# Queueing the first two LSTM units' gate products into the last graph rounds, with the bias row's product moved ahead and round 0 reordered

**Profiler page.** The page is one execution under the profiler, slowest core; times in us unless marked ns, Lnnn a source line. Parts: engine busy times, 40 slices in busy tenths (PEclk is TensorE's granted clock), DMA queues, the critical chain, the costliest instruction groups (busy, mean ns, idle before and its releaser), DMA issues. The chain is left out here.

```text
span 571.2 us, 12647 instructions
## 1 busy us (share of the span) xinstructions
PE 537.5 (94%) x3719; PEld 437.3 (77%) x3719; DVE 449.4 (79%) x1271; ACT 440.1 (77%) x1089; POOL 324.1 (57%) x376
## 2 busy tenths in 40 slices
PE   7899996988999999999999999899999999999983
PEld 7799995755777789888877777777877877777761
DVE  2567773888777877777765788799999999999982
ACT  2677775888666676675856655699999999999992
POOL 2554541466544442423422567658888888888646
PEclk9999999999999999999999999999999999999998
DMA  7900000000000000000000000001111111111101
GB/s 203 288 4 2 1 1 1 1 1 1 1 0 0 1 1 2 1 0 1 0 2 0 1 9 10 29 21 38 48 46 37 37 55 37 37 46 46 49 21 37
DMA packets 18727, 15.91 MB, mean 28 GB/s; under 512 B 1248, under 2 KB 16000, under 8 KB 18688
## 3 DMA queue, kind: packets, MB, share of 16 engines
q1 hardware_dynamic: 18048, 15.14, 8.9%
q10 hardware_dynamic: 640, 0.28, 0.2%
HBM read 7.03 MB, written 4.19 MB: 20 GB/s over the span
## 5 line engine op out<-in xcount | busy, mean ns | idle before, releaser
L998 ACT ACTIVATE prob<-prob,neg_max 128x256 f32<-128x256 f32 x256 | 141.8, 592 | 0.1
L500 ACT ACTIVATE gate<-bank,bias_half 128x512 f32<-128x512 f32 (+2 forms) x164 | 108.0, 673 | 11.1 <-DVE hid L621 8.3
L666 PE MATMUL bank<-h_hi,w_hi 128*128 128x512 f32 (+2 forms) x230 | 92.6, 403 | 6.8 <-ACT gate L500 4.2
L386 POOL TENSOR_TENSOR ax_lo<-hid,ax_hi 128x512 fp32r<-128x512 f32 (+2 forms) x32 | 48.1, 1503 | 87.4 <-DVE ax_hi L625 87.4
L1049 DVE CUSTOM_DVE_ANT_0 prob<-bank,masked 128x256 f32<-128x256 f32 x256 | 91.5, 414 | 3.3 <-PE bank L1128 3.3
L667 PE MATMUL bank<-h_lo,w_hi 128*128 128x512 f32 (+2 forms) x230 | 91.0, 396 | 0.0
L668 PE MATMUL bank<-h_hi,w_lo 128*128 128x512 f32 (+2 forms) x230 | 90.9, 395 | 0.0
L386 POOL TENSOR_TENSOR h_lo<-hid,h_hi 128x512 fp32r<-128x512 f32 (+2 forms) x34 | 54.1, 1592 | 62.3 <-DVE h_hi L625 62.3
L621 DVE SCALAR_TENSOR_TENSOR hid<-gate,h1b 128x512 f32<-128x512 f32 (+2 forms) x66 | 54.6, 828 | 41.5 <-ACT h1b L507 21.0
L507 ACT ACTIVATE h1b<-cell 128x512 f32<-128x512 f32 (+2 forms) x66 | 39.7, 614 | 60.0 <-DVE cell L611 47.2
L998 ACT ACTIVATION_READ_ACCUMULATOR prob<-prob,neg_max 128x1 f32 x256 | 73.1, 285 | 0.0
(11 more groups left out here) (131 smaller groups left out, 1278.5 us busy)
## 6 DMA issues: line engine op xcount, KB each, us to landing
adj_nat<-res SPq DMA_DIRECT2D x32, 128.0 KB, 2.0
out_dram<-result SPq DMA_DIRECT2D x32, 128.0 KB, 1.8
res<-in_x_dram SPq DMA_DIRECT2D x1, 512.0 KB, 7.3
adj_nat<-in_adj_dram SPq DMA_DIRECT2D x1, 256.0 KB, 3.2
res<-in_x_dram SPq DMA_DIRECT2D x1, 256.0 KB, 5.5
wqkv<-in_L_gnn_W_dram SPq DMA_DIRECT2D x1, 192.0 KB, 8.8
graph_rows<-in_L_gnn_Wg_dram ACTq DMA_DIRECT2D x2, 64.0 KB, 4.9
graph_rows<-in_L_gnn_bg_dram ACTq DMA_DIRECT2D x2, 64.0 KB, 6.1
```

The costliest lines, as they stand in the source:

```text
L386: pool.tensor_tensor(dst, full, hi.bitcast(F32), ALU.subtract).then_inc(lo_done[slot], 1)
L500: act.activation(gate[:, slot, g, w], bank[:, bank_of(p, seq, slot, g), w], ACT.Tanh, bias=b, scale=1.0 if g == 2 else 0.5).then_inc(gate_ ...
L666: pe.matmul(out_ap, lhs_hi, rhs_hi, start=start, stop=False)
L998: ins = act.activation(p, p, ACT.Exp, scale=-1.0, bias=neg_max[:, slot, col:col + 1], accum_out=prob_sum[:, slot, col:col + 1])
```

**Timings so far.**

| what | before |
|---|---|
| median of three runs | 573.48 us |
| profiled execution | 572.98 us, span 571.2 us |
| TensorE (PE) busy | 537.5 us (94%) |
| VectorE (DVE) busy | 449.4 us (79%) |
| ScalarE (ACT) busy | 440.1 us (77%) |
| GpSimd (POOL) busy | 324.1 us (57%) |
| `graph_rows<-in_L_gnn_bg_dram`, 2 transfers of 64.0 KB | 6.1 us from issue to landing |

**Reference program.**

```python
h = relu(einsum('ts,bsh->bth', adj, x @ Wg0 + bg0))
h = relu(einsum('ts,bsh->bth', adj, h @ Wg1 + bg1))
for p in range(1, 5):                       # windows of p tokens
    nw = T // p
    wins = h[:, :nw * p, :].reshape(B * nw, p, H)
    last = _lstm_last(Wih[p-1], Whh[p-1], bih[p-1], bhh[p-1], wins)   # gates i, f, g, o
    h = h.at[:, arange(nw) * p + (p - 1), :].set(last.reshape(B, nw, H))
x = layernorm(x + h)
x = layernorm(x + attention(x, W, adj))     # 4 heads, masked by adj, per batch
```

**Change tried.** The products of unit 0's gates g and i go in front of the second weight's product in round 15, those of gate o behind layer 2 of that round; unit 1's three gates come behind the last round, each with only the wait for its own bank. They are left out of the LSTM loop. In the head the product of the bias row goes ahead of adj*x of unit 0, into another bank, with VectorE's copy ahead of the split of Wg0, and four of ten filler products are dropped. In round 0 layer 1 of unit 1 goes ahead of the second weight's product of unit 0.

```diff
 (VectorE, head)
+                dve.wait_ge(bg0_ps, 1)
+                dve.tensor_copy(bg0_adj[:], bank[:, PSUM_HW, 0:T]).then_inc(bg0_made, 1)
+                dve.wait_ge(bg0_made, 1)
+                dve.wait_ge(bg_loaded, 32)
+
                 dve.wait_ge(wg0_loaded, 16)
                 dve.tensor_copy(wg0_hi[:], wg0[:]).then_inc(wg0_made, 1)
...
-                    if isinstance(r, int) and r == -1:
-                        dve.wait_ge(bg0_ps, 1)
-                        dve.tensor_copy(bg0_adj[:], bank[:, 7, 0:T]).then_inc(bg0_made, 1)
-                        dve.wait_ge(bg0_made, 1)
-                        dve.wait_ge(bg_loaded, 32)
 (TensorE)
-                keep_busy(10)
+                keep_busy(6)
+                pe.wait_ge(adjT_made, 1)
+                pe.wait_ge(bg_loaded, 32)
+                for s in range(C):
+                    last = pe.matmul(bank[:, PSUM_HW, 0:T], bg0_rows[:], adjT[:, s, :], start=(s == 0),
+                                     stop=(s == C - 1))
+                last.then_inc(bg0_ps, 1)
                 pe.wait_ge(adjT_made, 2)
...
+                def first_gate(unit, g):
+
+                    cols = slice(g * P, (g + 1) * P)
+                    product3(cut(bank[:, unit * GATES + g], 1, unit), w_hi[:, 0, 0, cols], w_lo[:, 0, 0, cols],
+                             tokens(h_hi, 1, unit, 0), tokens(h_lo, 1, unit, 0)).then_inc(pre_done[unit], 1)
+
                 def graph_round(r, slot):
                     nxt = 1 - slot
                     if there(r + 1) and r != 0:
                         adj_x(r + 1, nxt)
+                    if r == 0:
+                        layer1(1, 1)
+                    if r == UNITS - 1:
+
+                        pe.wait_ge(s_hh, UNITS // 2)
+                        pe.wait_ge(s_hl, UNITS // 2)
+                        pe.wait_ge(w_lo_made, 1)
+                        pe.wait_ge(s_h1b, UNITS - 1)
+                        first_gate(0, 2)
+                        pe.wait_ge(s_axl, UNITS - 1)
+                        first_gate(0, 0)
                     if there(r):
                         weight2(r, slot)
                     if there(r - 1):
                         layer2(r - 1, nxt)
-                    if there(r + 1):
+                    if there(r + 1) and r != 0:
                         layer1(r + 1, nxt)
+                    if r == UNITS - 1:
+                        pe.wait_ge(s_h1b, UNITS)
+                        first_gate(0, 3)
...
                 layer1(0, 0)
 
-                pe.wait_ge(bg_loaded, 32)
-                for s in range(C):
-                    last = pe.matmul(bank[:, 7, 0:T], bg0_rows[:], adjT[:, s, :], start=(s == 0), stop=(s == C - 1))
-                last.then_inc(bg0_ps, 1)
                 pe.wait_ge(bg0_made, 1)
                 pe.wait_ge(wg1_loaded, 16)
                 graph_rounds(pe, graph_round)
 
-                pe.wait_ge(s_axl, UNITS)
-                pe.wait_ge(s_h1b, UNITS)
+
+                pe.wait_ge(s_hl, UNITS - 1)
+                first_gate(1, 2)
                 pe.wait_ge(s_hw, UNITS)
-
+                first_gate(1, 0)
                 pe.wait_ge(s_hh, UNITS)
                 pe.wait_ge(s_hl, UNITS)
+                first_gate(1, 3)
+
+                pe.wait_ge(s_axl, UNITS)
...
                 def gate_products(p, seq, slot, t):
+                    if (p, seq) == (1, 0):
+                        return
```

**Effect.** About level: a run takes 0.41% less time than it did.

The changed kernel takes 570.53 us, the median of 7 executions (569.82 to 572.98), against 573.69 us (572.34 to 573.98) for the kernel before. The ratio is 0.9959, 95% interval 0.9944 to 0.9975: 2.4 us faster by the ratio (0.0041 of 573.69), 3.2 us by the medians.

A forecast was written before the change was run, and what follows sets the result against it. It took ScalarE and the VectorE chain behind it to pace the p = 1 steps, so the first gate's start counts. Seam 2.6 us off, head 0: 573.5 - 2.6 = 570.9 us, range 569.8 to 572.2.

The forecast's parts named there:

- The holes: End of graph rounds: six matmuls (about 1.44 us) fit TensorE's 1.45 us wait, three (0.72 us) its 1.42 us wait.
- The seam's gain: Graph rounds' end to LSTM start: first gate directly follows the last unit's evacuation, 2.6 us saved, reaching the end nearly whole.
- The remark that unit 1's products come before ScalarE asks for them: LSTM start: unit 1's gate products still come before ScalarE asks for them, some 2 us later; no separate gain stated.
- The head: Ahead of the graph rounds, with round 0: bias row's change and new order come out even, 0 within 0.3 us.
- the new order of round 0 comes out even: Head: second weight's product at about 17.0 instead of 16.38, layer 1 of unit 1 at 16.3 instead of 17.59 us.
- the bias row's product and copy were to leave the path: Head: the bias row's product and copy no longer lie on the path, worth 0.9 to 1.4 us.
- its way to the slow side: Late bias transfers stall adj*x over 1 us, round 0 adds another, p = 1 halves seam's gain: 574.3 us; slower 0.03.

**Why the prediction was right, and where two of its terms were not.**

**The main cause is the seam**, where the graph rounds end and the LSTM starts. With the gate products of the first two LSTM units queued between the last graph rounds' products and the head left as before, the kernel took 569.97 us against 573.55. In seven profiles, the time from the second weight's product of the last unit to the end is 483.4 to 483.7 us without the queue and 479.9 to 480.1 us with it: 3.6 us, of which nothing is given back in the 470 us that follow. The forecast of 570.9 us (measured 570.53) was right for this reason.

**The holes held the products, as forecast.** Six matmuls went into TensorE's 1.45 us wait and three into its 1.42 us wait. The last unit's second-weight product still starts 0.06 us after ScalarE's relu ends (91.27 after 91.21; before 87.55 after 87.49), so the unit that ends the graph rounds is not held up.

**The seam's gain was put too low: 2.6 us, measured 3.6.** The forecast counted only ScalarE's idle time ahead of the first gate. The first gate does start 2.8 us sooner behind that product (6.52 us after it instead of 9.34). The term that was missing is unit 1. Before, TensorE delivered the first six gates at one per 0.72 us (three matmuls at 0.24 us), which is slower than ScalarE takes them; with all six ready it takes one each 0.54 to 0.57 us (97.79, 98.33 and 99.47 us for the first, second and fourth). Queueing unit 0's gates alone, with unit 1's left in the LSTM loop, left 481.0 us behind the same point, 0.9 us more than with both. Thus about 2.6 us come from unit 0's queue and 0.9 us from unit 1's. The remark that unit 1's products come before ScalarE asks for them was correct; what they were worth was not counted.

**The head was put at 0, within 0.3; it costs 1.5 us by itself.** With the head's changes alone (the bias row's product early, round 0 reordered) the kernel took 575.02 us against 573.55 (ratio 1.0033, interval 1.0016 to 1.0051). On top of the queued gate products they cost 0.6 us by the medians (570.53 against 569.97) and 1.2 by the means. Two assumptions failed.

First, the claim that the new order of round 0 comes out even: layer 1 of unit 1 was to run 1.3 us earlier and to pay for the second weight's product of unit 0, which it passes. With the old order put back in the changed kernel, the time was 568.89 us instead of 570.53; with the new order added to the kernel that has only the gate products queued, 571.28 instead of 569.97. Layer 1 of unit 1 gained nothing by it: it starts 3.69 us after layer 1 of unit 0 in either order (17.08 after 13.39 in the old, 19.03 after 15.34 in the new), and the 4.93 us of the kernel before (17.59 after 12.66) had shrunk by the early bias row alone. It waits for a ScalarE copy and a VectorE subtraction that come after unit 0's relu in ScalarE's queue, and the second weight's product, which needs only that relu, now waits behind it: 4.47 us after layer 1 of unit 0 instead of 2.48. The forecast had the two products about right relative to each other (0.7 us apart, measured 0.78), but counted no cost for what follows. With the clock at 1.00 throughout the head (filler products over its waits), that delay still held up the last unit's second-weight product by 1.3 us: it started 74.97 us after layer 1 of unit 0 instead of 73.66.

In some executions the clock comes on top. In the changed kernel's profile the granted clock went from 1.00 to 0.50 behind that wait, from about 19.6 to 23.1 us, which is 1.2 instead of 2.4 GHz, and adj*x products started every 0.21 us instead of every 0.12. This agrees with the Trainium skill, page "TensorE: Matmul & The Clock Gate", section "Wait — 56ns, not 53.3ns?", which states a start-to-start of the column count over 1.2 GHz while the array is cold (worked out from that for 256 columns, an estimate of 0.213 us). With filler products, whose results nothing uses, over both waits the clock stayed at 1.00 in the profile and the slowest of six executions was 570.70 us, against 572.98 us for the changed kernel.

Second, the bias row's product and copy were to leave the path, worth 0.9 to 1.4 us. They did: layer 1 of unit 1 follows that of unit 0 1.2 us sooner. But the bias rows land late, and adj*x of unit 0, which had started at 8.94 us, is queued behind their product. That product started at 9.83 us in the changed kernel's profile and at 9.10, 9.37, 9.37 and 9.96 in the four others that have it early. The program makes it wait for both loads of bias rows (`bg_loaded, 32`), though it uses only the first, which is issued 1.1 us ahead of the second (1.23 and 2.30 us); what a wait for the first alone would give was not tried. The forecast had this only as its way to the slow side, with adj*x stalled by over a microsecond. That stall happened in the profiled execution (adj*x of unit 0 started at 11.32 us), but the seam outweighed it.

**So the sum came out near the mark partly by luck, because two errors offset each other**: a seam 1.0 us larger, and a head 0.6 us (by the medians, on top of the queued products) to 1.5 us (by itself) dearer than written. What the early bias product is worth alone stays open. With the old order of round 0 it gave 568.89 us against 569.97 without it, and with the clock at 1.00 the last unit's second-weight product came 0.5 us earlier with it than in the kernel before (87.05 against 87.55). But the executions overlap, and the same head, in the kernel with unit 0's gates alone, showed a mean clock below 0.994 in eight of twelve executions, against two of five in the kernel with both units', so that five are too few to tell.

**What to carry to other kernels.**

Where a stage ends in a drain (its last units leave the engine waiting between products), look at what the next stage's first engine needs, and queue those products into the drain's waits as soon as their own inputs and their own bank are free; count the whole first burst, not only the first item, since a burst that is ready also runs at the consumer's pace. When reordering an in-order queue, ask of each item what it now waits behind: a product that was ready and is put behind one that is not has lost its time, and a longer gap on TensorE can cost again in clock. To weigh two halves of a change, choose an instant between them and compare the times on either side of it: here the seam's value came out to 0.2 us where whole times scattered over three.

**What was not expected of the hardware.**

- The same wait of TensorE did not always have the same consequence. A 2.00 us wait that ended at about 16.5 us left the clock at 1.00 in the profile of the kernel before and was followed by 0.50 in that of the kernel with the queue alone, though both run the same instructions up to there. A wait for the bias rows of 2.72 us was followed by 0.50 in the changed kernel, one of 2.96 us by 1.00 in the kernel with the old order. The Trainium skill, "TensorE: Matmul & The Clock Gate", section "What's actually happening", says that the point at which the clock rises varies from run to run. Here more varied: whether it fell at all.
- With this goes the scatter: the head's changes alone gave 573.98 to 577.64 us although the instructions are the same each time, the longer the lower the mean clock (0.992 or 0.993 up to 574.66 us, 0.990 or less from 575.38 us). In the profiles everything behind the last unit's second-weight product repeats to 0.3 us among kernels with the same seam.
